# Attention's products and the adjacency's low part move from VectorE to ScalarE and GpSimd; the mask becomes a bitwise and

### What is the reference?

```python
xw = einsum('bcnt,dc->bdnt', x, W_w) + W_b
x_in = transpose(xw, (0, 3, 2, 1)); h = x_in.sum(axis=1)
e = Wh1 + transpose(Wh2, (0, 2, 1)); adj_w = e * cw      # Wh1 = h @ a[:c], Wh2 = h @ a[c:]
adj1 = softmax(relu(einsum('btnc,mc->bnm', x_in, memory) * scale), axis=-1)
adj2 = softmax(relu(einsum('bnc,bmc->bnm', h, h) * scale), axis=-1)
adj_f = stack([adj1, adj2], axis=-1) @ fc_w[0] + fc_b[0]
adj_w = softmax(adj_w + adj_f * cwa, axis=-1)
_, idx = top_k(adj_w, int(n * 0.8)); mask = zeros.at[..., idx].set(1.0)
adj = adj_w * mask
xh = einsum('bcnt,bnm->bcmt', xw, adj)
xh = einsum('bcnt,cd->bdnt', xh, theta)
out = einsum('bcnt,dc->bdnt', xh, conv_w) + conv_b
return out * emb + skip                                   # skip = x
```

### What does the change do?

For each row tile, ScalarE scales both softmaxes (VectorE scaled the first and added in one instruction before), and GpSimd adds them, multiplies by cwa and adds the first term. The low part of the adjacency is taken by GpSimd. The mask, before a comparison with a product over two tensors, becomes a bitwise and of the marked copy with a constant that clears one bit: -2.0, the mark, becomes zero; values in (-1, 0] stay. The side tasks of rows, their normalising and the masking come one unit earlier.

```diff
 
 DROP = N - KEEP
 ROUNDS = (DROP + 7) // 8
+
 MARK = -2.0
+KEEP_BITS = np.int32(-2 ** 30 - 1)
 
 
 MAKE = [49, 52, 10, 16]
 SEARCH = [0, 0, 30, 30]
 SPREAD = [30, 30, 30, 30]
-MASK = [31, 32, 60, 61]
+MASK = [30, 31, 59, 60]
 
 MAKE_1 = [5, 8, 22, 26]
 SEARCH_1 = [20, 20, 38, 38]
 SPREAD_1 = [18, 18, 20, 20]
-MASK_1 = [38, 39, 59, 60]
+MASK_1 = [38, 39, 58, 59]
 PROJECT_H, PROJECT_WH = 45, 47
 PROJECT_WH_0 = 50
 
...
                 nc.scalar.activation(w[:, 0, :], w[:, 0, :], ACT.Exp, bias=sneg[:, i, 0:1], accum_out=ssum[:, i, 0:1])
                 nc.scalar.activation(w[:, 1, :], w[:, 1, :], ACT.Exp, bias=sneg[:, i, 1:2], accum_out=ssum[:, i, 1:2]).then_inc(exp_done, 1)
 
-            def scale_second(a, i):
-                act.wait_ge(coef_ready, a * NT + i + 1)
-                w = work[:, i % WB, 1, :]
-                nc.scalar.activation(w, w, ACT.Identity, bias=fc_sb[:, 2:3], scale=coef[:, i, 1:2]).then_inc(second_ready, 1)
+            def scale_both(a, i):
+                act.wait_ge(coef_ready, 2 * (a * NT + i + 1))
+                w0, w1 = work[:, i % WB, 0, :], work[:, i % WB, 1, :]
+                nc.scalar.mul(w0, w0, coef[:, i, 0:1])
+                nc.scalar.activation(w1, w1, ACT.Identity, bias=fc_sb[:, 2:3], scale=coef[:, i, 1:2]).then_inc(second_ready, 1)
 
             def row_exp(a, i):
                 act.wait_ge(lneg_ready, a * NT + i + 1)
...
                 for a, i in making(b, u, 3):
                     exps(a, i)
                 for a, i in making(b, u, 5):
-                    scale_second(a, i)
-                for a, i in making(b, u, 9):
+                    scale_both(a, i)
+                for a, i in making(b, u, 8):
                     row_exp(a, i)
-                for a, i in making(b, u, 11):
+                for a, i in making(b, u, 10):
                     normalise(a, i)
                 for a, i in masking(b, u, 1):
                     high_adj(a, i)
...
         def _(pool):
             x_flat = x.rearrange("b q c k n -> (b q) c k n")
 
+            steps = [0]
+
             def add_logits(a, i):
-                pool.wait_ge(attn_ready, a * NT + i + 1)
-                nc.gpsimd.tensor_tensor(prob[:, i, :], prob[:, i, :], work[:, i % WB, 0, :], ALU.add).then_inc(logit_sum, 1)
+                w0, w1 = work[:, i % WB, 0, :], work[:, i % WB, 1, :]
+                pool.wait_ge(second_ready, a * NT + i + 1)
+                nc.gpsimd.tensor_tensor(w0, w0, w1, ALU.add).then_inc(pool_step, 1)
+                steps[0] += 1
+                pool.wait_ge(pool_step, steps[0])
+                nc.gpsimd.tensor_tensor(w0, w0, cwa_sb[:, i, :], ALU.mult).then_inc(pool_step, 1)
+                steps[0] += 1
+                pool.wait_ge(pool_step, steps[0])
+                pool.wait_ge(first_ready, a * NT + i + 1)
+                nc.gpsimd.tensor_tensor(prob[:, i, :], prob[:, i, :], w0, ALU.add).then_inc(logit_sum, 1)
+
+            def low_adj(a, i):
+                pool.wait_ge(ahi_ready, a * NT + i + 1)
+                nc.gpsimd.tensor_tensor(adj_lo[:, a % 2, i, :], prob[:, i, :], adj_hi[:, a % 2, i, :], ALU.subtract).then_inc(alo_ready, 1)
 
             def side(b, u):
-                for a, i in making(b, u, 7):
+                for a, i in making(b, u, 6):
                     add_logits(a, i)
+                for a, i in masking(b, u, 2):
+                    low_adj(a, i)
 
             def split_x(g):
                 if g < STEPS:
...
             def coefficients(a, i):
                 dve.wait_ge(exp_done, a * NT + i + 1)
                 after(step(V.reciprocal(coef[:, i, :], ssum[:, i, :])))
-                step(V.tensor_scalar(coef[:, i, 0:1], coef[:, i, 0:1], fc_sb[:, 0:1], None, ALU.mult))
+                V.tensor_scalar(coef[:, i, 0:1], coef[:, i, 0:1], fc_sb[:, 0:1], None, ALU.mult).then_inc(coef_ready, 1)
                 V.tensor_scalar(coef[:, i, 1:2], coef[:, i, 1:2], fc_sb[:, 1:2], None, ALU.mult).then_inc(coef_ready, 1)
 
             def first_term(a, i):
...
                 if i == 0:
                     dve.wait_ge(erow_ready, a + 1)
                     dve.wait_ge(wh1_ready, a + 1)
-                step(V.scalar_tensor_tensor(prob[:, i, :], e_row[:, :], wh1[:, i:i + 1], cw_sb[:, i, :], ALU.add, ALU.mult))
-
-            def attention(a, i):
-                w0, w1 = work[:, i % WB, 0, :], work[:, i % WB, 1, :]
-                dve.wait_ge(second_ready, a * NT + i + 1)
-                dve.wait_ge(coef_ready, a * NT + i + 1)
-                after(step(V.scalar_tensor_tensor(w0, w0, coef[:, i, 0:1], w1, ALU.mult, ALU.add)))
-                V.tensor_tensor(w0, w0, cwa_sb[:, i, :], ALU.mult).then_inc(attn_ready, 1)
+                V.scalar_tensor_tensor(prob[:, i, :], e_row[:, :], wh1[:, i:i + 1], cw_sb[:, i, :], ALU.add, ALU.mult).then_inc(first_ready, 1)
 
             def row_max(a, i):
                 dve.wait_ge(logit_sum, a * NT + i + 1)
...
 
             def apply_mask(a, i):
                 after(replaced[a, i, ROUNDS - 1])
-                V.scalar_tensor_tensor(prob[:, i, :], rest[:, i, :], MARK, prob[:, i, :], ALU.is_gt, ALU.mult).then_inc(masked, 1)
-
-            def low_adj(a, i):
-                dve.wait_ge(ahi_ready, a * NT + i + 1)
-                V.tensor_tensor(adj_lo[:, a % 2, i, :], prob[:, i, :], adj_hi[:, a % 2, i, :], ALU.subtract).then_inc(alo_ready, 1)
+                V.tensor_scalar(prob[:, i, :].bitcast(I32), rest[:, i, :].bitcast(I32), keep_sb[:, 0:1], None, ALU.bitwise_and).then_inc(masked, 1)
 
             def make_bias(b):
                 dve.wait_ge(bias_done, b + 1)
...
                     first_term(a, i)
                 for a, i in making(b, u, 4):
                     coefficients(a, i)
-                for a, i in making(b, u, 6):
-                    attention(a, i)
-                for a, i in making(b, u, 8):
+                for a, i in making(b, u, 7):
                     row_max(a, i)
-                for a, i in making(b, u, 10):
+                for a, i in making(b, u, 9):
                     row_reciprocal(a, i)
                 for a, i in masking(b, u, 0):
                     apply_mask(a, i)
-                for a, i in masking(b, u, 2):
-                    low_adj(a, i)
                 r = b + 2
                 if 1 < r < B:
                     for j in chunks_at(u):
```

More of the change, by code:

```diff
@@ L8 @@
 F32R = mybir.dt.float32r
+I32 = mybir.dt.int32
 ALU = mybir.AluOpType
@@ L82, in refills_at, with build @@
     return [j for j in range(CHUNKS) if 11 * j // 8 + 2 == u]
-def build(nc, x, xt, x_time, w_nat, w_t, w_b, theta_t, conv_t, conv_b, mem_t, a_vec, cw, cwa, fc, emb, out):
+def build(nc, x, xt, x_time, w_nat, w_t, w_b, theta_t, conv_t, conv_b, mem_t, a_vec, cw, cwa, fc, emb, keep_bits, out):
     with ExitStack() as ctx:
@@ L129, in build @@
         a_sb = sb("a_sb", [P, 2])
+        keep_sb = sb("keep_sb", [P, 1], I32)
         fc_sb = sb("fc_sb", [P, 3])
@@ L180, in build @@
         second_ready = sem("second_ready")
-        attn_ready = sem("attn_ready")
+        first_ready = sem("first_ready")
         logit_sum = sem("logit_sum")
@@ L187, in build @@
         masked = sem("masked")
+        pool_step = sem("pool_step")
         ahi_ready = sem("ahi_ready")
@@ L190, in build @@
         dve_step = sem("dve_step")
-        N_WEIGHTS, N_TABLES = 16 * 9, 16 * 3
+        N_WEIGHTS, N_TABLES = 16 * 10, 16 * 3
         def stage_slots(c):
@@ L241, in _ @@
             sp.dma_start(fc_sb[:, :], fc.to_broadcast([P, 3])).then_inc(weights_in, 16)
+            sp.dma_start(keep_sb[:, :], keep_bits).then_inc(weights_in, 16)
             for c in range(STAGE, CHUNKS + STAGE):
@@ L734 @@
         ("emb", v["L0_conv_emb"].reshape(C, N)[:, ::-1]),
+        ("keep_bits", np.full((P, 1), KEEP_BITS, np.int32)),
     ]
```

### What did one profiled run look like?

One profiled execution on the slowest core, in us unless ns is written; L12 is line 12 of the kernel. 1 busy time (PEld: TensorE's weight loads), 2 busy tenths in 40 slices (PEclk: granted clock), 3 DMA queues, 4 the chain that ended last, 5 costly groups with the idle time before them and its releaser, 6 DMA issues.

```text
span 2046.8 us, 23949 instructions
## 1 busy us (share of the span) xinstructions
PE 1913.4 (93%) x8196; PEld 1544.8 (75%) x8196; DVE 1689.4 (83%) x2427; ACT 935.5 (46%) x1120; POOL 1569.1 (77%) x1316
## 2 busy tenths in 40 slices
PE   0959989999999999999999999999999999999997
PEld 0427867787887877878787878878778888888885
DVE  7796999999979998899979999799989787643333
ACT  0314534544454454545455554544546454444442
POOL 0105878888888788888888888887888898888886
PEclk9979989999999999999999999999999999999999
DMA  9847989799998999899998999899997889989997
GB/s 359 291 166 211 307 262 272 202 308 293 325 267 226 327 301 319 219 277 305 314 298 212 324 291 324 240 250 320 307 266 198 227 211 241 233 220 231 233 233 171
DMA packets 150073, 541.35 MB, mean 264 GB/s; under 512 B 17089, under 2 KB 17601, under 8 KB 149953
## 3 DMA queue, kind: packets, MB, share of 16 engines
q1 hardware_dynamic: 113088, 405.59, 56.9%
q0 software_dynamic: 36864, 134.23, 34.6%
HBM read 405.54 MB, written 134.22 MB: 264 GB/s over the span
## 4 chain that ended last, share of the span: by engine, by line
PE 58%; DVE 36%; issue 3%; DMA 2%; POOL 0%; ACT 0%; POOLq 0%; SPq 0%; DVEq 0%; ACTq 0%
PE ps_y L337 14%; PE ps_y L338 14%; PE ps_y L339 14%; DVE low L621 5%; DVE o_sb L683 5%; DVE xs L568 5%; DVE rest L630 5%; DVE y_lo L677 4%; PE ps_out L362 4%; PE ps_out L364 4%; PE ps_out L363 4%; DVE work L600 3%; DVE adj_lo L638 3%; DMA stage<-x_time_dram 2%; DVE prob L634 2%
## 5 line engine op out<-in xcount | busy, mean ns | idle before, releaser
L530 POOL TENSOR_TENSOR o_sb<-o_sb,x_nat 128x512 f32<-128x512 f32 x512 | 667.8, 1339 | 300.9 <-DVE o_sb L683 226.2
L337 PE MATMUL ps_y<-adj_hi,xt_hi 128*128 128x512 f32 x2048 | 804.1, 393 | 35.3 <-DVE adj_lo L638 35.3
L338 PE MATMUL ps_y<-adj_lo,xt_hi 128*128 128x512 f32 x2048 | 799.7, 390 | 0.0
L339 PE MATMUL ps_y<-adj_hi,xt_lo 128*128 128x512 f32 x2048 | 799.2, 390 | 0.0
L520 POOL TENSOR_TENSOR xt_lo<-xt_in,xt_hi 128x512 fp32r<-128x512 f32 x512 | 679.1, 1362 | 69.2 <-ACT xt_hi L474 69.1
L683 DVE TENSOR_TENSOR o_sb<-ps_out,emb_sb 128x1024 f32<-128x1024 f32 x256 | 311.8, 1218 | 304.1 <-PE ps_out L364 304.1
L486 ACT CAST y_hi<-ps_y 128x1024 fp32r<-128x1024 f32 x256 | 258.9, 1011 | 527.9 <-PE ps_y L339 527.9
L337 PEld LDWEIGHTS ps_y<-adj_hi,xt_hi 128*128 128x128 f32 x2048 | 386.5, 189 | 120.6 <-DVE adj_lo L638 38.5
L338 PEld LDWEIGHTS ps_y<-adj_lo,xt_hi 128*128 128x128 f32 x2048 | 386.4, 189 | 81.4 <-issue 1.4
L339 PEld LDWEIGHTS ps_y<-adj_hi,xt_lo 128*128 128x128 f32 x2048 | 386.2, 189 | 80.9
L480 ACT COPY x_nat<-bias_e 128x1024 f32<-128x1024 f32 x256 | 269.3, 1052 | 122.1 <-POOL o_sb L530 76.6
(11 more groups left out here) (89 smaller groups left out, 1119.1 us busy)
## 6 DMA issues: line engine op xcount, KB each, us to landing
xt_in<-xt_dram SPq DMA_DIRECT2D x256, 512.0 KB, 4.5
x_nat<-x_dram POOLq DMA_DIRECT2D x256, 512.0 KB, 7.8
out_dram<-o_sb SPq DMA_DIRECT2D x256, 512.0 KB, 4.9
stage<-x_time_dram SPq DMA_DIRECT2D x224, 512.0 KB, 8.4
stage<-x_dram SPq DMA_DIRECT2D x32, 512.0 KB, 4.5
cw_sb<-cw_dram SPq DMA_DIRECT2D x1, 1024.0 KB, 7.7
cwa_sb<-cwa_dram SPq DMA_DIRECT2D x1, 1024.0 KB, 10.0
memT_sb<-mem_t_dram SPq DMA_DIRECT2D x1, 256.0 KB, 5.7
```

Source lines behind the costliest of these rows:

```text
L337: nc.tensor.matmul(o, xt_hi[:, g % XS, s, i, :], hi, start=i == 0, stop=False)
L338: nc.tensor.matmul(o, xt_hi[:, g % XS, s, i, :], lo, start=False, stop=False)
L339: last = nc.tensor.matmul(o, xt_lo[:, g % XS, s, i, :], hi, start=False, stop=i == NT - 1)
L530: nc.gpsimd.tensor_tensor(o_sb[:, g % OB, s, :], o_sb[:, g % OB, s, :], x_nat[:, g % XN, s, :], ALU.add).then_inc(row_done, 1)
```

### How long did it take before?

| measure | value |
|---|---|
| median of 3 executions | 2046.61 us (2045.06 to 2053.5) |
| the profiled execution | 2048.64 us, its span 2046.8 us |
| TensorE busy | 1913.4 us (93%) |
| VectorE busy | 1689.4 us (83%) |
| GpSimd busy | 1569.1 us (77%) |
| ScalarE busy | 935.5 us (46%) |
| chain that ended last | PE 58%, DVE 36%, issue 3%, DMA 2% |

### What happened to the run time?

New time over old: 1.0065, so slower.

The changed kernel takes 2063.05 us (median of 8) where the kernel before took 2053.04 us beside it. The ratio on record is 1.0065 [1.0052, 1.0079]; it is not the quotient of these two medians, which is 1.0049. The profiled executions span 2060.4 us and 2046.8 us; that of the kernel before is one of its faster ones, so the 13.6 us between them is more than the 10.0 us between the medians.

What follows compares the result with a forecast made beforehand. TensorE was taken to bound the steady part. 16 to 20 us of scaling waits and 3 us of start-up gained, up to 4 lost, gave about 16 us net: 2030 us, range 2006 to 2052.

Steps and rivals of the forecast that it cites:

- VectorE loses some 180 us, so half or more of TensorE's 32.7 us of waiting for the scaled output goes.: With about 180 of VectorE's 1689 us busy time gone, TensorE's wait for VectorE's scaling of the output falls 16 to 20 us.
- the forecast saving: 16 to 20 us off TensorE's 32.7 us of waiting for VectorE's scaling of the output.
- The stretched instructions hold back the rest, so moving them frees it.: On in-order VectorE, stretched instructions (product 2301 ns on average, 0.74 us in start-up) hold back the scaling and y's low part.
- GpSimd has room of some 40 us per batch; at a batch's end up to 4 us may be lost.: GpSimd takes 16 us more per batch, idling some 40; about 8 us arrive at the already back-to-back batch end; up to 4 lost.
- The strongest case for slower: GpSimd 3 us later at every batch change, TensorE waiting and losing clock: near 2068 us; slower by over 0.5% given 0.18.
- The 10.7 us of later waits for the low part stay or grow a little.: TensorE's 10.7 us of waits for the adjacency's low part after the first batch's start-up should stay or grow a little.
- The mask gets shorter.: On VectorE, the change should shorten the mask, 40 us in all.
- Start-up gains 3 us.: In start-up, about 6 us of serial VectorE work goes and the longer GpSimd chain gives back about 3: 3 us gained.

### Why the forecast of a gain was wrong

The main cause of the slowdown is the move of attention's products from VectorE to GpSimd, together with the earlier units of the row tasks that came with it. With that part undone, and the mask and the low part left as changed, the kernel took 2038.31 us instead of 2063.05, 0.9933 of the kernel before instead of 1.0065. In the traces batches 1 to 5 took 1173.4 us with it undone, 1195.1 in the changed kernel and 1180.5 before. Of those 21.7 us, 11.4 are idle time of TensorE and 10.3 longer busy time; its time at half clock there was 30.7 us in the changed kernel and 6.8 with the move undone, and half of the difference, an estimated 12.0 us, covers the longer busy time.

- **"VectorE loses some 180 us, so half or more of TensorE's 32.7 us of waiting for the scaled output goes."** This step failed. VectorE's busy time did fall, from 1689.4 to 1560.1 us, but the wait grew to 45.3 us. VectorE runs in order, and its row maximum now needs the result of three chained GpSimd instructions that stand behind GpSimd's own step work. It stood 93.8 us for them (3.4 us before), and the scaling of the output stood behind it. With the row maximum two units (one step) later that wait was 8.4 us, TensorE's wait 15.3 us and the kernel took 2047.82 us. Then the forecast saving does come, 17.4 us off that wait, but TensorE waits for GpSimd instead. The forecast counted the work taken from VectorE and put the new dependence in its queue at nothing, though the row maximum was also moved one unit earlier.
- **"The stretched instructions hold back the rest, so moving them frees it."** The stretch was real, but it moved to the next instruction that waits for GpSimd: the mask, at 2007 ns on average and 7.25 us at a batch's end. The mask of a batch's end came, behind VectorE's wait for the logits, just as GpSimd worked directly behind its issue of a DMA; all seven of the 32 masks that took over 2 us met GpSimd there, and none of the kernel before's masks, the longest of them 1.78 us, met it in its first instruction behind an issue. With attention's products put back the same mask took 1005 ns on average. With the mask in a form that does not wait the changed kernel took 2049.67 us.
- **"GpSimd has room of some 40 us per batch; at a batch's end up to 4 us may be lost."** The average did not help there: at the end of batch 3 the changed kernel's GpSimd paused for no more than 0.08 us at a time from 1099.81 to 1117.26 us. TensorE's waits in the last two steps of batches 1 to 5, none before, came to 17.4 us, and the time at half clock between start-up and the last output rose from 23.9 to 41.0 us, by estimate a further loss of 8.5 us. The strongest case for slower named lateness at the batch's end and clock, but had TensorE waiting for GpSimd. It waited for VectorE, which waited for GpSimd; that the time of 2063.05 us came near the 2068 us of that case is in part luck.
- **"The 10.7 us of later waits for the low part stay or grow a little."** They vanished. With mask and low part changed and attention left on VectorE the kernel ran at 0.9933, with the mask alone at 0.9968; so the low part, with the earlier masking, is worth about 0.35% by their difference; it was not run alone.
- **"The mask gets shorter."** True by itself: with the new mask alone the kernel before took 2043.73 us, 0.9968, and the mask 1180 ns instead of 1275. In the changed kernel the mask took 2007 ns, and the old form 2168: with that put back the kernel took 2070.51 us, 1.0093.
- **"Start-up gains 3 us."** It gained nothing: batch 0 began at 130.2 us instead of 129.4 and batch 1 at 404.5 instead of 404.2. VectorE stood 10.4 us for the logits before batch 0, 2.1 before the change; with the row maximum later it stood 4.7 us and batch 0 began at 123.2.

What is shown: attention's move, with its earlier units, costs about 25 us, all but a few of them in batches 1 to 5. VectorE's wait for the logits and the mask's wait for GpSimd both cost: undoing either brings 13 to 15 us, and both together only 16. Of what the later row maximum brings, 8.6 us lie before batch 1, so the 15 us are not one chain at the batches' ends.

What stays open: the other 8 us or so. With both waits undone batches 1 to 5 still took 1185.1 us against 1173.4 with attention put back, with 23.9 us at half clock against 6.8, and TensorE waited for GpSimd's low parts at the batches' starts. But the later units in that run also shift ScalarE's work, so that this is all GpSimd's own lateness was not shown. Nor was the move run with the units of the kernel before, which would tell the move from the earlier row maximum.

### What carries over to other kernels?

Moving work off a busy in-order engine helps only if nothing left in its queue then needs the result sooner than the new engine makes it: look for the consumer on the old engine and where it stands in the order. Judge the new engine's room in the stretch where the work arrives, not by its average. And undo a change of several parts one by one: here the mask was a gain, the mask and the low part together a larger one, and the third part hid them.

### What did the runs show of the hardware that was not expected?

A VectorE instruction that contends with GpSimd waited in some places for the one GpSimd instruction under way and in others through a run of them, up to 7.53 us, until GpSimd paused. What tells the two apart in the traces is GpSimd's issue of a DMA. In the six executions with a mask that can wait, 222 masks, products and low parts of VectorE began while GpSimd worked and had paused since its last issue: none took over 1.79 us. Seventy began while GpSimd worked and had not paused since: 67 took 2.49 us or more, and all 49 that met its first instruction behind the issue took at least 3.76. Of 66 that began during an issue itself, one took 4.74 us and the others no more than alone. No run moved the issue, so that it is the cause is not shown.

The old mask with two tensor inputs and the new one with a single input both did so, at 2168 and 2007 ns on average at the same place, while match_replace kept its 675 ns. Alone, the bitwise and takes 0.48 us and match_replace 0.68, as long as the old mask: the time of an instruction alone does not tell whether it can wait.

GpSimd's records in such a run are longer without its work being slower: the first addition of the skip directly behind an issue shows 1.56 us (median) and behind a pause 1.29, but the second starts 1.25 and 1.26 us after it.
